# Two layer norms and the routing of a mixture in one stage, by groups of four sequences

## The diff under test

The norm stage is gone and the routing stage does its work too, group by group, with four streams that are interleaved by hand.

- The second norm no longer reads `x1`. From a row's variance v the first root is r1 = (v + 1e-5)^-0.5; the variance of the normalised row is q = v r1 r1, and the second root r2 = (q + 1e-5)^-0.5. `xh` is then made from `h` in one step, with scale r1 r2 and shift -mean r1 r2.
- Roots come from ScalarE, as a logarithm and an exponential, no longer from GpSimd. The normalising itself moves from VectorE to ScalarE (Identity with scale and shift by row). `x1` is written by ScalarE too, after the routing of all groups.
- All twelve loads are issued at the start of the merged stage, and ScalarE, TensorE and later VectorE wait for all twelve.
- The router's bias comes as one product per group over 64 columns instead of one per sequence; the counts are one pair of products per group.
- The softmax, the choice and the running sum go by group.
- The shared expert's first layer moves from ahead of the counts to places beside the scatters: group 0 behind the totals, group g + 1 between the biases and the second layer of group g.
- The merged stage has 50 semaphores; the two stages had 8 and 34.

The core of the diff (lines beginning with a space are context; declarations and the unchanged tail are left out):

```diff
             @block.gpsimd
             def _(pool):
-                norm_pool(nc, pool, n0, m, s, 0)
-                norm_pool(nc, pool, n1, m, s, 1)
+                nc.gpsimd.memset(eps[:, :], EPS)
+                nc.gpsimd.memset(ones[:, :], 1.0).then_inc(s["consts"], 1)
+                pool.wait_ge(s["slot_done"], 1)
+                pool.wait_ge(s["xh_done"], GROUPS)
...
             @block.scalar
             def _(act):
+                def root1(g):
+                    act.wait_ge(s["mom_done"], g + 1)
+                    nc.scalar.activation(log1[:, seqs(g)], mom[:, seqs(g), 1], ACT.Ln, bias=eps[:, 0:1]).then_inc(s["ln1_done"], 1)
+                    act.wait_ge(s["ln1_done"], g + 1)
+                    nc.scalar.activation(r1[:, seqs(g)], log1[:, seqs(g)], ACT.Exp, scale=-0.5).then_inc(s["r1_done"], 1)
...
+                def normal(g):
+                    act.wait_ge(s["shift_done"], g + 1)
+                    for b in range(GS * g, GS * (g + 1)):
+                        last = nc.scalar.activation(x["xh"][:, b, :], m.h[:, b, :], ACT.Identity, bias=shift[:, b:b + 1], scale=rr[:, b:b + 1])
+                    last.then_inc(s["xh_done"], 1)
...
+                nc.scalar.preload_act_table_set("natural_log_exp_and_others")
+                act.wait_ge(s["consts"], 1)
+                act.wait_ge(s["w_in"], 192)
...
+                act.wait_ge(s["shift1_done"], GROUPS)
+                for b in range(BATCH):
+                    last = nc.scalar.activation(x["x1"][:, b, :], m.h[:, b, :], ACT.Identity, bias=shift1[:, b:b + 1], scale=r1[:, b:b + 1])
+                last.then_inc(s["x1_done"], 1)
                 for g in range(GROUPS):
                     for c in range(FC):
                         act.wait_ge(s["up_mm"], FC * g + c + 1)
...
             @block.vector
+                def second_variance(g):
+                    dve.wait_ge(s["r1_done"], g + 1)
+                    nc.vector.tensor_tensor(q1[:, seqs(g)], mom[:, seqs(g), 1], r1[:, seqs(g)], ALU.mult).then_inc(s["q1_done"], 1)
+                    dve.wait_ge(s["q1_done"], g + 1)
+                    nc.vector.tensor_tensor(q[:, seqs(g)], q1[:, seqs(g)], r1[:, seqs(g)], ALU.mult).then_inc(s["q_done"], 1)
+
+                def row_shift(g):
+                    dve.wait_ge(s["r2_done"], g + 1)
+                    nc.vector.tensor_tensor(rr[:, seqs(g)], r1[:, seqs(g)], r2[:, seqs(g)], ALU.mult).then_inc(s["rr_done"], 1)
...
+                statistics(0)
+                statistics(1)
+                second_variance(0)
+                row_shift(0)
+                second_variance(1)
+                statistics(2)
+                statistics(3)
+                dve.wait_ge(s["w_in"], 192)
+                maxima(0)
+                row_shift(1)
+                second_variance(2)
+                second_variance(3)
+                softmax(0)
+                choose(0)
+                row_shift(2)
+                maxima(1)
+                counted(0)
+                row_shift(3)
+                softmax(1)
+                choose(1)
...
             @block.tensor
-                for t in range(BATCH):
-                    nc.tensor.matmul(small[:, t, :], m.ones_row[0:1, 0:P], b[:, :], start=True, stop=False, skip_group_check=True)
-                    last = nc.tensor.matmul(small[:, t, :], x["hT"][:, t // GS, t % GS * P:(t % GS + 1) * P], w[:, :], start=False, stop=True,
-                                            skip_group_check=True)
+                def route(g):
+                    pe.wait_ge(s["hT_done"], g + 1)
+                    nc.tensor.matmul(m.bank[g][:, 0:GS * E], m.ones_row[0:1, 0:P], b4[:, :], start=True, stop=False, skip_group_check=True)
+                    for j in range(GS):
+                        last = nc.tensor.matmul(logits[g][:, j, :], x["hT"][:, g, j * P:(j + 1) * P], w[:, :], start=False, stop=(j == GS - 1),
+                                                skip_group_check=True)
...
+                shared_up(0)
+                pe.wait_ge(s["comb_done"], 1)
+                for g in range(GROUPS):
+                    turn_weights(g)
                     pe.wait_ge(s["combT_done"], g + 1)
...
                     last.then_inc(s["bias_mm"], 1)
+                    if g + 1 < GROUPS:
+                        shared_up(g + 1)
```

More of the change, by code:

```diff
@@ L2067, in mixture1_norm_stage @@
     with ExitStack() as mem:
         def sb(name, shape, dt=FP32):
[L2069 to L2073 removed]
+            return mem.enter_context(nc.sbuf_tensor("r1_" + name, shape, dt))
@@ new lines, in mixture1_route_stage @@
+        w, b4 = sb("w", [P, E]), sb("b4", [1, GS * E])
+        eb2 = sb("eb2", [E, D])
+        sw1, sb1, sw2, sb2 = sb("sw1", [P, SHARED1]), sb("sb1", [P, SHARED1 // P]), sb("sw2", [P, SHARED1 // P, D]), sb("sb2", [1, D])
+        iota, earlier, ones, eps = sb("iota", [P, E]), sb("earlier", [P, P]), sb("ones", [P, P]), sb("eps", [P, 1])
+        stats, mom = sb("stats", [P, BATCH, 6]), sb("mom", [P, BATCH, 2])
+        log1, r1, q1, q, log2, r2, rr, shift, shift1 = (sb(n, [P, BATCH]) for n in ("log1", "r1", "q1", "q", "log2", "r2", "rr", "shift", "shift1"))
@@ new lines, in mixture1_route_stage @@
+        mx, zs, rz = sb("mx", [P, BATCH]), sb("zs", [P, BATCH]), sb("rz", [P, BATCH])
+        shifted, scores = sb("shifted", [P, BATCH, E]), sb("scores", [P, BATCH, E])
+        top, index, indexf = sb("top", [P, BATCH, 8]), sb("index", [P, BATCH, 8], U32), sb("indexf", [P, 2, BATCH])
+        chosen = [sb("chosen%d" % k, [P, BATCH, E]) for k in range(2)]
+        both, before = sb("both", [P, BATCH, E]), sb("before", [P, BATCH + 1, E])
+        places, product, pos = sb("places", [P, BATCH, E]), sb("product", [P, 2, BATCH, E]), sb("pos", [P, 2, BATCH])
@@ L2189, in _, with statistics @@
-                nc.vector.tensor_tensor(comb[:, :, :], r["scores"][:, :, :], r["both"][:, :, :], ALU.mult).then_inc(s["comb_done"], 1)
+                def statistics(g):
+                    for b in range(GS * g, GS * (g + 1)):
+                        last = nc.vector.bn_stats(stats[:, b, :], m.h[:, b, :])
+                    last.then_inc(s["stats_done"], 1)
+                    dve.wait_ge(s["stats_done"], g + 1)
+                    for b in range(GS * g, GS * (g + 1)):
+                        last = nc.vector.bn_aggr(mom[:, b, :], stats[:, b, :])
+                    last.then_inc(s["mom_done"], 1)
@@ new lines, in counted @@
+                def counted(g):
+                    dve.wait_ge(s["both_done"], g + 1)
+                    for b in range(GS * g, GS * (g + 1)):
+                        dve.wait_ge(s["before_done"], b + 1)
+                        nc.vector.tensor_tensor(before[:, b + 1, :], before[:, b, :], both[:, b, :], ALU.add).then_inc(s["before_done"], 1)
+                nc.vector.memset(before[:, 0, :], 0.0).then_inc(s["before_done"], 1)
+                statistics(0)
+                statistics(1)
+                second_variance(0)
```

277 lines of the change are left out of this document (159 added, 118 removed).

## The computation

```
x  = (h - mean(h)) / sqrt(var(h) + 1e-5)                       # tower's norm, kept: x + moe_out is added to h
xn = (x - mean(x)) * rsqrt(var(x) + 1e-5) * g + b              # mixture's norm
gate = softmax((xn @ router_w + router_b) / 0.7)               # 16 experts
vals, idx = top_k(gate, 2)
comb = sum(one_hot(idx) * vals)
mix = sum_e comb[e] * (silu(xn @ ew1[e] + eb1[e]) @ ew2[e] + eb2[e])
shared = 0.25 * (silu(xn @ sw1 + sb1) @ sw2 + sb2)
moe_out = mix + shared
```

## The kernel as it stood

| | us |
|---|---|
| median of 3 runs | 2463.74 |
| the runs | 2461.71 to 2469.28 |
| the profiled execution | 2469.01 |
| its span | 2467.0 |
| norm stage and its end, from first DMA to first DMA of the next | 23.3 |
| routing stage, from its first DMA to the end of the last copy | 95.9 |

### One profiled run, no edit

How to read it: one execution, slowest core, us unless ns; L and a number is a source line. 1 busy time by engine, 2 the same in 40 slices (tenths; PEclk the granted TensorE clock), 3 DMA queues, 4 the chain that set the end, 5 groups by cost and what they waited for, 6 DMA issues and landing times. The chain is left out here.

```text
span 2467.0 us, 39881 instructions
## 1 busy us (share of the span) xinstructions
PE 1960.1 (79%) x14288; PEld 1308.2 (53%) x14288; DVE 1460.7 (59%) x2733; ACT 999.0 (40%) x2325; POOL 1129.6 (46%) x1103
## 2 busy tenths in 40 slices
PE   7977899999975779856477774999877999653991
PEld 5544578777764559733122241666524666442550
DVE  4657755656302312145798966989787999341452
ACT  3652344444432104314666646555474555000110
POOL 3112834455551040050499932988716999105004
PEclk9988899999986559978699996999987999756995
DMA  7000111111110027410132200222101222000662
GB/s 279 1 1 20 40 34 36 34 23 34 40 28 1 7 92 223 139 32 16 37 83 74 77 13 19 82 73 69 44 3 62 74 74 70 3 6 28 199 192 66
DMA packets 196125, 149.72 MB, mean 61 GB/s; under 512 B 93348, under 2 KB 155262, under 8 KB 194413
## 3 DMA queue, kind: packets, MB, share of 16 engines
q1 hardware_dynamic: 191340, 138.55, 19.8%
q0 software_dynamic: 4608, 8.86, 1.3%
HBM read 108.73 MB, written 39.19 MB: 60 GB/s over the span
## 5 line engine op out<-in xcount | busy, mean ns | idle before, releaser
L1628 POOL TENSOR_TENSOR mc_hc<-mc_states,mc_c_sb 128x1024 f32<-128x1024 f32 x192 | 451.4, 2351 | 62.6 <-DVE mc_states L1718 53.7
L1718 DVE TENSOR_TENSOR_SCAN mc_states<-psum,mc_dbu 128x512 f32<-128x512 f32 x384 | 459.4, 1217 | 13.8 <-ACT psum L1639 6.4
L1756 PE MATMUL psum<-mc_hc,ident 128*128 128x512 f32 x768 | 412.1, 633 | 51.4 <-POOL mc_hc L1628 51.4
L1639 ACT ACTIVATE psum<-dt,a 128x508 f32<-128x508 f32 x384 | 261.3, 686 | 18.8 <-DVE mc_states L1718 17.9
L787 POOL TENSOR_TENSOR fw_tmp<-zeros 128x30 f32<-128x30 f32 (+14 forms) x240 | 124.8, 520 | 254.9 <-DMA zeros<-fw_blocks 236.7
L1618 POOL TENSOR_TENSOR mc_dbu<-dtu,mc_b_sb 128x384 f32<-128x384 f32 x192 | 191.2, 997 | 13.6 <-ACT mc_b_sb L1646 13.6
L1756 PEld LDWEIGHTS psum<-mc_hc,ident 128*128 128x128 f32 x768 | 123.8, 192 | 117.5 <-POOL mc_hc L1628 73.1
L1704 DVE TENSOR_TENSOR mc_dbu<-psum,dtu 128x640 f32<-128x640 f32 x192 | 153.7, 800 | 7.3 <-PE psum L1733 7.0
L791 POOL TENSOR_TENSOR zeros<-zeros,fw_tmp 128x30 f32<-128x30 f32 (+14 forms) x240 | 130.5, 544 | 18.8
L1646 ACT ACTIVATE mc_b_sb<-psum 128x192 f32<-128x192 f32 x192 | 63.3, 330 | 167.9 <-PE psum L1739 167.3
L824 ACT ACTIVATE fw_U<-psum 32x512 f32<-32x512 f32 x128 | 75.3, 588 | 136.0 <-PE psum L1071 80.6
(11 more groups left out here) (409 smaller groups left out, 4291.8 us busy)
## 6 DMA issues: line engine op xcount, KB each, us to landing
mc_c_sb<-c_rows SPq DMA_DIRECT2D x192, 256.0 KB, 3.2
e_w<-in_L_ffn_ew SPq DMA_DIRECT2D x64, 256.0 KB, 3.2
slots_x<-zeros SPq DMA_DIRECT2D x12, 1024.0 KB, 14.3
e_x<-slots_x SPq DMA_DIRECT2D x96, 128.0 KB, 2.4
slots_y<-e_y SPq DMA_DIRECT2D x96, 128.0 KB, 1.9
e_w<-in_L_ffn_w SPq DMA_DIRECT2D x64, 128.0 KB, 2.3
fw_blocks<-fw_A SPq DMA_DIRECT2D x128, 32.0 KB, 1.7
zeros<-fw_blocks SPq DMA_DIRECT2D x8, 512.0 KB, 3.7
```

Source lines behind the costliest of these rows:

```text
L1628: nc.gpsimd.tensor_tensor(hc[:, k % 2], states[:, k % 2], c_sb[:, k % AHEAD, :].unsqueeze(1).to_broadcast([P, HALVES, GT]), ALU.mult).then ...
L1639: nc.scalar.activation(decay4[:, f, :, 1:P], z["dt"][:, f, cols].rearrange("p (b t) -> p b t", b=GS)[:, :, 1:P], ACT.Exp, scale=z["a"][:, ...
L1718: nc.vector.tensor_tensor_scan(out=states[:, k % 2, f, :], data0=decay_ps[:, f, :], data1=dbu[:, k % 2, f, :], initial=0.0, op0=ALU.mult, ...
L1756: last = nc.tensor.matmul(y_ps[:, f, :], m.ident, hc[:, k % 2, f, :], start=False, stop=(n == NSTATE - 1), skip_group_check=True)
```

## Forecast, written ahead of the run

It took the work up to `slots` as a chain with hardly two engines busy, then TensorE as bound beside the scatters. The expert stage's first load moves from 909.12 to 883.8, 25.3 us less: 2440.6 us, range 2432 to 2456.

## On the chip

The kernel now needs 1.2% less time.

| | before | after |
|---|---|---|
| median, us (runs) | 2466.22 (2461.71 to 2469.28) | 2436.93 (2432.14 to 2437.61) |
| ratio, 95% interval | | 0.9876 (0.9857 to 0.9895) |
| profiled execution, its span | 2469.01, 2467.0 | 2437.61, 2435.9 |
| first DMA of the norm or merged stage to first load of the expert stage | 123.55 | 94.89 |

What follows compares the result with a forecast made beforehand.

Steps and rivals of the forecast that it cites:

- the scatters end last: Rival beside the scatters: TensorE is done before 873.9 and GpSimd sets the end; gain 29.4 us, 2436.5, chance 0.06.
- loads: Start of the merged stage: twelve loads at once take 6.2 us; the 5.3 us wait between the old stages is gone.
- groups 1, 2, 3: Front, later groups to their logits: ScalarE's order sets them, logits done at 808.4, 815.6 and 821.4.
- last group on VectorE: Softmax, choice and running sum of the last group: 5.5 us, between 2.8 and all of the old 11.26.
- first bias to VectorE's end: Beside the scatters: the old 42.05 us to VectorE's last operation, plus 10.5 for pairs, minus 10.3 from higher clock.
- The chain to slots: Front, from loads through logits, choice, counts and places: `slots` stand at 832.4 instead of 859.86, 27.5 us earlier.
- ScalarE's order: Front: normalising of group 1 waits behind group 0's exponentials, adding 1.1 us; group 2's gain and shift wait behind group 3's normalising.
- Pairs: Beside the scatters: three 512-column pairs add 10.5 us and a higher clock behind them saves 10.3, so they pay for themselves.
- Stage end: From VectorE's end to the expert stage's first load: 4.36 us before, plus 1.4 for clearing 16 more semaphores, 5.8.
- the first reading: Old kernel beside the scatters: TensorE with VectorE behind it sets the end, 3.4 us after the last scatter.
- The groups don't overlap: Rival in the front: each group waits through the choice before, 14.4 us a group; 2.8 us gain left, 2463, chance 0.06.
- slower: Rival in the expert stage: it stays at 1.2 GHz for long, costing 111 us over all 32 tiles; 2552, chance 0.03.

Runs made afterwards that it cites:

- e4: Against the changed kernel, ScalarE and TensorE wait for the first four loads only, the other eight having their own semaphore; ratio to before 0.9873, stage 90.61 us.
- e10: Against the changed kernel, same instructions in another order on ScalarE, VectorE and TensorE; ratio to before 0.9880, stage 91.06 us.
- e1: Against the changed kernel, the shared expert's first-layer products of groups 1 to 3 left out; ratio to before 0.9876, stage 93.54 us.
- e12: Against the kernel before the change, the shared expert's output bias made a seventeenth row of the experts' biases; ratio 0.9999, stage 120.40 us.
- e7: Against the changed kernel, the shared expert's output bias made a seventeenth row of the experts' biases; ratio to before 0.9885, stage 92.37 us.
- e5: Against the changed kernel, each group's transposes wait for the choice of the group before; ratio to before 0.9927, stage 102.18 us.
- e9: Against the changed kernel, router's bias and counts put back to products per sequence; ratio to before 0.9952, stage 109.83 us.
- e3: Against the changed kernel, the 512-column pairs of groups 2 and 3 split, first product ahead of the gates' transposes; ratio to before 0.9891, stage 96.38 us.

## Review

### Why the prediction was right, and where it was not

The stage was forecast at 98.2 us and took 94.9; the median was forecast at 2440.6 and came at 2436.9. That is as near to the 2436.5 of the rival "the scatters end last" as a number can tell, but the trace shows VectorE ending last, by 5.2 us. Of the 3.3 us that the stage was forecast too long, 3.8 lie ahead of `slots` and 0.7 behind, less 1.2 that the block beside the scatters was forecast too short; so the sum is a little better than its parts. By the prediction's steps, in lengths:

| step | forecast | measured |
|---|---|---|
| loads | 6.2 | 6.54 |
| roots of group 0 | 2.3 | 1.92 |
| normalising to logits, group 0 | 6.6 | 6.36 |
| groups 1, 2, 3 | 7.7, 7.2, 5.8 | 7.01, 6.41, 5.16 |
| last group on VectorE | 5.5 | 4.65 |
| counts and totals left | 1.3 | 1.40 |
| places, with hand-offs | 4.2 | 3.57 |
| slots to first bias | 2.7 | 2.57 |
| first bias to VectorE's end | 42.9 | 44.12 |
| to the expert stage's first load | 5.8 | 5.18 |

- **The chain to slots** was right in mechanism: every link was there, in the order forecast. It was 3.8 us too long, spread over the links: 2.1 in groups 1 to 3, 1.5 in the last group's choice and the places, which were sized from operations over 256 columns and a stretch with idle time in it.
- **Loads.** That ScalarE's wait for all twelve is on the path was right, and e4 takes 4.4 of its 6.5 us away. That the wait between the old stages was gone was half the truth: 6.55 us there, 6.54 at the head now.
- **ScalarE's order.** The prediction saw that group 1's normalising stands behind group 0's exponentials, and group 2's gain and shift behind group 3's normalising, and priced both groups within 0.8 us. It did not ask what another order would give; e10 shows 5.3 us, with VectorE's and TensorE's orders changed too.
- **Pairs.** The sum was right for a partly wrong reason. Of the three second layers forecast at 2.4 GHz two were, and each saved more than 3 us in place of 2.5; group 0's took 7.67. The rest came from biases (1.08 for group 0's) and the second pair (2.83). The rule behind it, that the high clock follows a pair, does not hold in e1 and e10, so which parts gained was luck. Net cost 1.4 by e1, forecast 0.2.
- **Stage end.** With 16 more semaphores to clear it was 0.82 longer on this path, not 1.4. A price for each does not come out of the runs: the one more of e4 went with 0.4, and behind the last scatter 16 more (e12 to e7) with 1.4, which is the 0.09 that the prediction took.
- **The step that failed** is the first reading: that TensorE set the end by 3.4 us over the scatters. It took one stage end, 4.36, for whatever came last. Behind the last scatter 6.6 us were needed (e12), so the margin was some 1.1. The rival "the scatters end last" was priced 2 us too early for it: with 8.0 to 8.2 behind the scatters, the first load could not have come before 92.5.
- **"The groups don't overlap"** was priced at 22.5 us; e5, which holds back the transposes, shows 7.0. The working added up a whole group's chain four times, though the code lets the statistics, roots and normalising of a group run ahead of the choice before it.
- **What no step named alone:** the products in fewer, wider rows. They were inside the terms for logits and counts, and e9 shows them as twice the overlap. With 14.6 and 7.0, some 10 of the 31.3 us are left. The loads and the stage's line are hardly among them, as 6.55 and 6.54 us show; what remains is the norm stage itself, which kept VectorE busy for 19.11 us in two passes, and overlap that e5 left in place. That is argued from the traces: these parts were not undone one by one, and the parts need not add.
- **The expert stage** and all behind it kept their time, against the rival "slower": from its first load to the end of the span 1557.9 before and 1558.3 after.

### What to carry to other kernels

Ask of each hand-written row of instructions what stands behind its waits: another order on three engines won 5.3 us here, a cheaper engine for the same work 3.1. Small fp32 products cost by their number (0.43 us for 16 columns, 0.46 for 64), so a bias or a count for four sequences belongs in one product, or in a row that another product already has. And price what follows the last DMA on its own: an engine that ends last and a DMA that ends last did not have the same tail (4.4 us and 6.6 before the change). Last, know how far an unchanged part repeats before you read an edit of it: the block beside the scatters varied by 1.7 us.

### What the runs showed of the hardware

- Behind the last scatter's record 6.6 us (35 semaphores) to 8.0 and 8.2 (51 and 52) passed to the next stage's first load; behind VectorE's last operation it was 4.4 (34), 5.2 (50) and 5.5 (51, e4).
- Beside the scatters the mean granted clock was 0.50 without pairs of 512-column products (before, e1) and 0.69 with them (after). Of the pairs that ran at 1.2 GHz, wholly or nearly so, some were followed by 2.4 GHz (three after the change) and some were not (group 0's in e1, group 1's in e10); in the split case (e3) the clock rose where it was not expected. What decides was not settled.
- From 750 to 760 us of the span the unchanged delta-rule stage stood at a clock of 0.73 in one execution and 1.00 in another, and between 735 and 774 us its operations moved by 3.2 us against each other: more than several edits here were worth.
- Identity with scale and shift by row took 0.41 us for 128 columns of fp32 on ScalarE, the same on VectorE 0.28.
